# Edge attributes kept as two f32r parts, and the filters' first layer as one 60 x 384 product

## The chip, the cores and the metric

The kernel runs on one core of one Trainium2 chip. The metric is the device time of one execution in microseconds (us). Engines are named as in the profile: PE (TensorE, matmul), PEld (its weight loads), DVE (VectorE), ACT (ScalarE), POOL (GpSimd, which also writes the descriptors of the indirect DMAs) and SP (the queue that issues most direct DMAs).

## The reference

Two graph layers work on 1250 nodes of 512 values and 21250 edges; each adds its result to its input after a layer norm. The first one computes a filter for every edge from 20 edge attributes `f_ij`. That part matters here:

```python
h = shifted_softplus(f_ij @ Wf1 + bf1)      # (edges, 20) @ (20, 128) + 128
W = (h @ Wf2 + bf2) * rcut_ij[:, None]      # the kernel uses 512 of Wf2's columns
...                                         # products of W with gathered node rows
agg = jax.ops.segment_sum(x_ij, idx_i, num_segments=n)
```

The second is a graph convolution (two sparse products and three dense layers) over the same edges. It uses none of the edge attributes.

## The kernel before

The program has three stages, each a block in which every engine has its own instruction list; a stage begins when all engines have finished the one before.

**`prologue`** (to about 95 us) sorts the edges by source node and prepares data. Edge `e` sits on partition `e // 170` of 125 partitions. `REC` is a tile of 125 partitions with 170 records of 32 words (RW): 20 attributes, 4 factors (CO), the source's low bits (SRCL), a key (KEYS), the destination (DST), a one (ONE). ACT copies the attributes into it (L375, `move_attributes`), DVE writes the other fields (L513 to L517, L584, L585), and SP writes the tile to `rec_dram` (L317) once `s_moved` and `s_rec` say that it is complete. The sort's result, a list of record numbers by tile (`EIDX`), comes from 17 batches: DVE's `one_hots(n)` (L572 to L575), ACT's `scale_lanes(n)` (L370) and PE's `place(n)` (L630, L632), two batches in flight. POOL scales small weights (L467 to L471), then works out in a chain of small instructions where sums must be emptied (`blkt`, `bits`, `FLUSH`, `BLOCK`, L474 to L485), then clears the tiles `AT` and `AGG` (L489, L493). ACT clears three fifths of `AT` between batches (L402). The raw inputs lie in `AT` and `AGG` until then.

**`edge_loop`** (about 96 to 626 us) runs over 62 groups of three tiles of 128 edges (186 tiles), four groups in a ring of buffers. For a group, POOL gathers three sets of records (L753) and three of node rows (L759). PE turns the records (L1007, `turn`) into `psF`; ACT copies this to `fT` (L798, `attributes`); PE multiplies `fT` with the first layer's weights `wf1` into `psZ` (L1012, `z`): three products of 96 rows by 128 columns, since the 96 rows hold three tiles' records and each product's weights are zero in the other two's rows; the bias is the weights' row at ONE. ACT and DVE form the softplus (ACT L804, L806, L808, DVE L908), which is split into two f32r parts (`hu` L812 on ACT, `hr` L913 on DVE). For every tile PE makes the filter in `psW` (four products, L1016 to L1020), DVE multiplies it with the node's row (L931, L932, L935, `products`) and PE adds the results into `psA` and `psN` (L1030). When one of the 20 blocks of 64 nodes is complete, ACT and DVE empty `psA` and `psN` (L833, L835; L941 to L946).

The orders that matter are written out by hand. In `step`, ACT runs: softplus, `factors` for tile 0, `upper` (`hu`), `attributes` (`fT`), `factors` for tile 1, `begin_along` (L825), `factors` for tile 2. DVE runs: products of tile 0, `hots` (L894), `number` (L891), products of tile 1, `add_hidden` (L908), two keys (L899), `rest` (`hr`), products of tile 2, `end_along` (L922, which waits for `begin_along`), a key.

**`epilogue`** (about 626 us to the end) is dense work on the sums.

## Time and profile before

| | us |
|---|---|
| median of 3 runs | 777.47 (776.21 to 777.75) |
| the profiled execution's own time | 777.15 |
| its span, first to last instruction | 775.0 |
| PE busy / DVE busy | 677.8 / 605.7 |
| ACT busy / POOL busy | 506.7 / 427.4 |
| granted TensorE clock, mean over the span | 0.976 |

2.15 us of the profiled execution's time lie outside its span. The busy shares are averages over three stages with different limits, so the stages have to be read one by one.

### The profile page before, as it was taken

How to read it: one execution, taken by the hardware profiler on the slowest of the kernel's cores; microseconds unless marked ns; L12 is line 12 of the kernel's file. 1: busy time of each engine (PE TensorE's matmuls, PEld its weight loads, DVE VectorE, ACT ScalarE, POOL GpSimd, SP SyncE). 2: the span in 40 equal slices, each digit the busy share in tenths (PEclk: the TensorE clock that was granted, in tenths of full speed). 3: DMA queues.
4: the chain of work that ended last, by engine and by line, in shares of the span. 5: the costliest groups of instructions: out<-in, count | busy, mean ns of one | idle time of the engine just before them, and what ended most of it. 6: DMA issues, size and time to landing. Idle time of an engine off the chain costs nothing. (4 is left out here: it accounts for less than half of the span.)

```text
span 775.0 us, 19517 instructions
## 1 busy us (share of the span) xinstructions
PE 677.8 (87%) x5495; PEld 499.7 (64%) x5572; DVE 605.7 (78%) x1698; ACT 506.7 (65%) x1440; POOL 427.4 (55%) x464
## 2 busy tenths in 40 slices
PE   1578547999999999999999999999999988999997
PEld 0477525767777677777776777777777774884433
DVE  9989725888888889888888888889888849684003
ACT  0698535778878788787887778877877735271120
POOL 4183367777767777677777776776777306100000
PEclk9999958999999999999999999999999989999999
DMA  6543034565555554554545545546557836100003
GB/s 214 194 165 138 9 113 145 163 180 162 157 161 161 166 175 140 163 178 148 178 154 153 187 140 165 175 139 185 157 142 170 102 133 142 28 1 1 0 3 130
DMA packets 33293, 104.98 MB, mean 135 GB/s; under 512 B 7901, under 2 KB 14416, under 8 KB 33016
## 3 DMA queue, kind: packets, MB, share of 16 engines
q0 software_dynamic: 21024, 82.40, 36.6%
q1 hardware_dynamic: 11570, 21.83, 8.9%
q10 hardware_dynamic: 672, 0.43, 0.2%
q8 instruction: 13, 0.21, 0.1%
q14 instruction: 14, 0.11, 0.0%
HBM read 91.81 MB, written 9.54 MB: 131 GB/s over the span
## 5 line engine op out<-in xcount | busy, mean ns | idle before, releaser
L753 POOL DMA_INDIRECT loop_rec<-rec_dram,loop_stage x192 | 189.9, 989 | 98.1 <-issue 52.1
L818 ACT ACTIVATE loop_shot<-loop_hot,loop_rec 128x64 f32<-128x64 f32 x744 | 197.1, 337 | 25.6 <-DVE loop_hot L894 24.5
L1030 PE MATMUL loop_psA<-loop_prod,loop_shot 128*64 128x128 f32 x2604 | 205.0, 277 | 9.9 <-ACT loop_psA L835 6.2
L759 POOL DMA_INDIRECT loop_node<-node_dram,loop_rec x186 | 179.6, 965 | 59.5 <-issue 49.4
L1030 PEld LDWEIGHTS loop_psA<-loop_prod,loop_shot 128*64 128x64 f32 x2604 | 160.3, 137 | 61.2 <-issue 44.8
L922 DVE SCALAR_TENSOR_TENSOR loop_along<-loop_node,loop_rec,loop_along 128x128 f32<-128x128 f32 x372 | 103.1, 347 | 30.2 <-ACT loop_along L825 30.2
L935 DVE TENSOR_TENSOR loop_prod<-loop_psW,loop_node 128x384 f32<-128x384 f32 x186 | 102.0, 548 | 0.0
L931 DVE TENSOR_TENSOR loop_prod<-loop_psW,loop_node 128x256 f32<-128x256 f32 x186 | 78.2, 420 | 22.2 <-PE loop_psW L1020 15.3
L1016 PE MATMUL loop_psW<-bias,ones 128*128 128x512 f32 x186 | 89.5, 481 | 0.4
L1030 PE MATMUL loop_psA<-loop_prod,loop_hot 128*64 128x128 f32 x372 | 81.0, 300 | 0.0
L1030 PE MATMUL loop_psN<-loop_node,loop_khot 128*128 128x128 bf16 (+1 forms) x295 | 65.5, 282 | 12.6 <-issue 11.9
L1019 PE MATMUL loop_psW<-w2r,loop_hu 128*128 128x512 f32 x186 | 74.4, 400 | 0.0
L1018 PE MATMUL loop_psW<-w2u,loop_hu 128*128 128x512 f32 x186 | 74.1, 398 | 0.0
L1020 PE MATMUL loop_psW<-w2u,loop_hr 128*128 128x512 f32 x186 | 73.9, 398 | 0.0
L825 ACT ACTIVATE loop_along<-loop_node,loop_rec 128x128 f32<-128x128 f32 x186 | 60.4, 390 | 0.0
L1012 PEld LDWEIGHTS loop_psZ<-loop_fT,wf 96*128 96x128 f32 x372 | 52.4, 195 | 6.1 <-ACT loop_fT L798 0.7
L1012 PE MATMUL loop_psZ<-loop_fT,wf 96*128 96x128 f32 x372 | 53.0, 279 | 0.4 <-ACT loop_fT L798 0.4
L932 DVE TENSOR_TENSOR loop_prod<-loop_psW,loop_along 128x128 f32<-128x128 f32 x186 | 52.2, 281 | 0.0
L1016 PEld LDWEIGHTS loop_psW<-bias,ones 128*128 128x128 f32 x186 | 35.7, 192 | 24.0 <-issue 4.1
L899 DVE TENSOR_SCALAR loop_khot<-iotah,loop_rec 128x128 bf16<-128x128 f16 x186 | 50.9, 305 | 0.0
L812 ACT CAST loop_hu<-loop_hsum 128x384 fp32r<-128x384 f32 x62 | 31.5, 509 | 29.7 <-DVE loop_hsum L908 29.7
L913 DVE TENSOR_TENSOR loop_hr<-loop_hsum,loop_hu 128x384 fp32r<-128x384 f32 x62 | 35.3, 570 | 13.5 <-ACT loop_hu L812 12.1
(249 smaller groups left out, 1146.6 us busy)
## 6 DMA issues: line engine op xcount, KB each, us to landing
end_swap<-AT SPq DMA_DIRECT2D x2, 1600.0 KB, 13.6
loop_rec<-rec_dram,loop_stage POOLq DMA_INDIRECT x192, 2.7
loop_node<-node_dram,loop_rec POOLq DMA_INDIRECT x186
rec_dram<-sort_REC SPq DMA_DIRECT2D x1, 2656.2 KB
node_dram<-sort_X SPq DMA_DIRECT2D x10, 256.0 KB, 2.9
sort_X<-in_x_dram SPq DMA_DIRECT2D x1, 2304.0 KB
end_X<-in_x_dram SPq DMA_DIRECT2D x1, 2304.0 KB
out_dram<-end_YO SPq DMA_DIRECT2D x9, 256.0 KB, 2.0
```

The costliest lines, as they stand in the source:

```text
L753: pool.indirect_dma_start(out=rec[:, q, j, :], out_offset=None, in_=rec_dram, in_offset=bass.IndirectOffsetOnAxis(ap=stage[:, q, j:j + 1], ...
L759: pool.indirect_dma_start(out=node[:, q, j, :], out_offset=None, in_=node_dram, in_offset=bass.IndirectOffsetOnAxis(ap=rec[:, q, j, DST:DS ...
L818: last = act.activation(shot[:, p, j, c, :], hot[:, p, j, :], ACT.Copy, scale=rec[:, q, j, CO + c:CO + c + 1])
L922: last = dve.scalar_tensor_tensor(out=along[:, p, j, :], in0=node[:, q, j, C * (1 + i):C * (2 + i)], scalar=rec[:, q, j, CO + 1 + i:CO + 2 ...
L931: dve.tensor_tensor(prod[:, r, 0:2, :], psW[:, r, 0:2 * C].rearrange("p (k f) -> p k f", k=2), xs, ALU.mult)
L935: dve.tensor_tensor(prod[:, r, 3:6, :], wd, xv, ALU.mult).then_inc(prod_done, 1)
L1012: last = pe.matmul(psZ[:, P * j:P * (j + 1)], wf1[:, j, :], fT[:, :], start=True, stop=True)
L1016: pe.matmul(psW[:, r, :], ones3[:, :], bias3[:, :], start=True, stop=False)
L1018: pe.matmul(psW[:, r, :], hu[:, p, cols], w2u[:, :], start=False, stop=False)
L1019: pe.matmul(psW[:, r, :], hu[:, p, cols], w2r[:, :], start=False, stop=False)
L1020: pe.matmul(psW[:, r, :], hr[:, p, cols], w2u[:, :], start=False, stop=True).then_inc(w_ready, 1)
L1030: return pe.matmul(dst, left, right, start=False, stop=False, skip_group_check=True)
```

## The change

Records grow from 32 words to 68 (RW): words 0 to 19 and 40 to 59 hold the attributes rounded to f32r (the upper part), words 20 to 39 hold the rest that the rounding leaves. The order of the other fields is the same, and ONE is gone. The first layer's weights become one tile `wf3` of 60 rows: upper, upper, rest (`wfu`, `wfu`, `wfr`), so one product of 60 rows by 384 columns gives upper x upper + rest x upper + upper x rest. `turn` becomes three transposes, one for each tile, side by side in `psF`, and `fT` a tile of 60 x 384. The bias is added in the softplus (a bias for the absolute value, `max(z, -b)` in place of `max(z, 0)`), and what that leaves out goes through the second layer into `bias3` by one more product in the prologue.

In the prologue the upper part is written by ACT (the copy that was there), its second copy by POOL, and the rest by DVE. Some tiles move into `AT` and `AGG` to make room, so the clearing is cut differently: ACT clears AT[0:10] in two pieces, POOL AGG[0:15] and AT[16:20], and at the loop's start DVE clears AT[10:16] and ACT AGG[15:20].

```diff
-RW = 32
-CO, SRCL, KEYS, DST, ONE = 20, 24, 25, 27, 28
+FW = 3 * RBF
+CO, SRCL, KEYS, DST, RW = FW, FW + 4, FW + 5, FW + 6, FW + 8
...
         @block.sync
...
-            sp.wait_ge(s_moved, 2)
+            sp.wait_ge(s_moved, 4)
             sp.dma_start(rec_dram[1:E + 1, :].rearrange("(p c) w -> p c w", p=EP), REC[:, :, :]).then_inc(s_recs, 16)
             sp.dma_start(rec_dram[0:1, :], rec0[:, :]).then_inc(s_recs, 16)
+            sp.wait_ge(s_wf, 2)
+            for i, part in enumerate((wfu, wfu, wfr)):
+                sp.dma_start(wf3[RBF * i:RBF * (i + 1), :].bitcast(F32), part.bitcast(F32)).then_inc(s_wf3, 16)
...
         @block.scalar
...
             def move_attributes():
                 act.wait_ge(s_attr, 16)
-                act.copy(REC[:, :, 0:RBF], attr.rearrange("p (c w) -> p c w", w=RBF)).then_inc(s_moved, 1)
+                act.copy(REC[:, :, 2 * RBF:FW].bitcast(F32R), attr.rearrange("p (c w) -> p c w", w=RBF)).then_inc(s_moved, 1)
+                act.wait_ge(s_weights, 16 * 6)
+                act.copy(wfu, wfraw).then_inc(s_wf, 1)
...
             act.wait_ge(s_pos, 1)
-            act.wait_ge(s_moved, 1)
+            act.wait_ge(s_moved, 4)
             for n in range(9, BATCHES):
                 scale_lanes(n)
-                if n < 12:
+                if n < 11:
                     clear(AT, n - 9)
...
         @block.gpsimd
...
+            pool.wait_ge(s_wf, 1)
+            pool.tensor_tensor(wfr, wfraw, wfu, ALU.subtract).then_inc(s_wf, 1)
             pool.wait_ge(s_blkt, 1)
...
             pool.wait_ge(s_moved, 2)
+            pool.tensor_copy(REC[:, :, 0:RBF], REC[:, :, 2 * RBF:FW]).then_inc(s_moved, 1)
+            pool.wait_ge(s_moved, 4)
             pool.wait_ge(s_wtc, 4)
-            pool.memset(AT[:, 12:SB, :], 0.0).then_inc(s_cleared, 1)
             pool.wait_ge(s_gc, NB)
-            pool.wait_ge(s_bias, 3)
+            pool.wait_ge(s_bias, 4)
             pool.wait_ge(s_w2, 3)
-            pool.memset(AGG[:, :, :], 0.0).then_inc(s_cleared, 1)
+            pool.memset(AGG[:, 0:15, :], 0.0).then_inc(s_cleared, 1)
+            pool.wait_ge(s_wf3, 16 * 3)
+            pool.memset(AT[:, 16:SB, :], 0.0).then_inc(s_cleared, 1)
...
         @block.vector
...
-            for n in range(2, 7):
+            for n in range(2, 4):
+                one_hots(n)
+            dve.wait_ge(s_moved, 2)
+            dve.tensor_tensor(REC[:, :, RBF:2 * RBF].bitcast(F32R), attr.rearrange("p (c w) -> p c w", w=RBF),
+                              REC[:, :, 2 * RBF:FW].bitcast(F32R), ALU.subtract).then_inc(s_moved, 1)
+            for n in range(4, 7):
                 one_hots(n)
...
+            dve.tensor_tensor(bsum[0:33, :], bsum[0:33, :], psG[0:33, 0, :], ALU.add).then_inc(s_bias, 1)
...
         @block.tensor                      # in the prologue
...
+                    pe.matmul(psG[0:33, 0, :], bf1b[:, :], w2p, start=True, stop=True).then_inc(s_b1w, 1)
...
         @block.scalar                      # in the edge loop
...
-                act.copy(fT[:, :], psF[0:GT * RW, 0:P]).then_inc(fT_ready, 1)
+                act.copy(fT[:, :], psF[0:FW, 0:GT * P]).then_inc(fT_ready, 1)
...
-                act.activation(absz[:, :], psZ[:, 0:GT * P], ACT.Abs).then_inc(abs_done, 1)
+                act.activation(absz[:, :], psZ[:, 0:GT * P], ACT.Abs, bias=bf1c[:, 0:1]).then_inc(abs_done, 1)
...
         @block.tensor                      # in the edge loop
             def turn(q):
-                pe.transpose(psF[0:GT * RW, 0:P], rec[:, q, :, :].rearrange("p j w -> p (j w)"),
-                             ident[:, :]).then_inc(rec_turned, 1)
+                for j in range(GT):
+                    last = pe.transpose(psF[0:RW, P * j:P * (j + 1)], rec[:, q, j, :], ident[:, :])
+                last.then_inc(rec_turned, 1)
 
             def z():
-                for j in range(GT):
-                    last = pe.matmul(psZ[:, P * j:P * (j + 1)], wf1[:, j, :], fT[:, :], start=True, stop=True)
-                last.then_inc(z_ready, 1)
+                pe.matmul(psZ[:, 0:GT * P], wf3[:, :], fT[:, :], start=True, stop=True).then_inc(z_ready, 1)
...
```

The places where order and waits move are these. POOL's list in the prologue, before, from the last weight scaling to the clearing of `AT`:

```order
L471 TENSOR_SCALAR w2v<-w2v 128x128
L474 TENSOR_SCALAR sort_blkt<-sort_blkt 1x1 [waits sort_s_blkt,sort_p_chain]
...
L485 CAST BLOCK<-sort_blkt 1x187
L489 MEMSET AT 128x5120 [waits sort_s_moved,sort_s_wtc,sort_s_pos,sort_p_chain]
L493 MEMSET AGG 128x10240 [waits sort_s_w2,sort_s_bias,sort_s_gc]
```

The same stretch of POOL's list in the changed kernel:

```order
L491 TENSOR_SCALAR w2v<-w2v 128x128
L494 TENSOR_TENSOR AT<-AT 20x128 [waits sort_s_wf,sort_p_chain]
L496 TENSOR_SCALAR sort_blkt<-sort_blkt 1x1 [waits sort_s_blkt]
...
L507 CAST BLOCK<-sort_blkt 1x187
L510 COPY sort_REC<-sort_REC 125x170x20 [waits sort_s_moved,sort_s_pos,sort_p_chain]
L516 MEMSET AGG 128x7680 [waits sort_s_bias,sort_s_gc,sort_s_w2,sort_s_wtc,sort_s_moved]
L518 MEMSET AT 128x2560 [waits sort_s_wf3]
```

The chain from `blkt` to `BLOCK` now stands behind a subtraction that waits for ACT's `s_wf`, the copy inside `REC` stands behind the chain, and the last clearing waits for the DMAs into `wf3`. SP's list before, where it writes the records:

```order
L314 DMA node_dram<-sort_X 128x512 [waits sort_s_gc] x10
L317 DMA rec_dram<-sort_REC 125x5440 [waits sort_s_moved,sort_s_rec]
L318 DMA rec_dram<-sort_rec 1x32
L319 DMA b1c<-in_L_gnn_b_dram 128x1
```

and in the changed kernel:

```order
L326 DMA node_dram<-sort_X 128x512 [waits sort_s_gc] x10
L329 DMA rec_dram<-sort_REC 125x11560 [waits sort_s_moved,sort_s_rec]
L330 DMA rec_dram<-sort_rec 1x68
L333 DMA wf<-AT 20x128 [waits sort_s_wf]
L333 DMA wf<-AT 20x128 x2
L334 DMA b1c<-in_L_gnn_b_dram 128x1
```

The DMAs into `wf3` stand right behind the longer write. ACT's list in the loop, around `attributes`, before:

```order
L812 CAST loop_hu<-loop_hsum 128x384 [waits loop_h_added]
L798 COPY loop_fT<-loop_psF 96x128 [waits loop_z_ready,loop_rec_turned]
L818 ACTIVATE loop_shot<-loop_hot,loop_rec 128x64 [waits loop_hot_ready]
L818 ACTIVATE loop_shot<-loop_hot,loop_rec 128x64 x3
```

and in the changed kernel:

```order
L853 CAST loop_hu<-loop_hsum 128x384 [waits loop_h_added]
L839 CAST loop_fT<-loop_psF 60x384 [waits loop_z_ready,loop_rec_turned]
L859 ACTIVATE loop_shot<-loop_hot,loop_rec 128x64 [waits loop_hot_ready]
L859 ACTIVATE loop_shot<-loop_hot,loop_rec 128x64 x3
```

Nothing moves there; the copy stays between `hu` and the factors of tile 1, and has 384 columns in place of 128.

## Rows read from the trace of the kernel before

**Rows 1.** Timeline of the loop, PE, one group: start us, us, engine, line, operation
```profile
302.60 0.39 PE L1020 MATMUL loop_psW<-w2u,loop_hr 128*128 128x512 f32 x1
302.83 0.27 PE L1007 MATMUL loop_psF<-ident,loop_rec 128*96 128x128 f32 x1
303.08 0.32 PE L1030 MATMUL loop_psA<-loop_prod,loop_shot 128*64 128x128 f32 x1
...
307.75 0.83 PE L1012 MATMUL loop_psZ<-loop_fT,wf 96*128 96x128 f32 x6
308.52 0.32 PE L1030 MATMUL loop_psA<-loop_prod,loop_shot 128*64 128x128 f32 x1
```

**Rows 2.** Line L1007 (the turn) from 131 to 606 us: duration, first and last start
```profile
L1007 PE MATMUL loop_psF<-ident,loop_rec x59: 271/271/272, 131.2 to 605.5; 128*96 128x128 f32 x59
```

**Rows 3.** Timeline of the loop, DVE, from one softplus sum to the next
```profile
304.19 0.55 DVE L908 SCALAR_TENSOR_TENSOR loop_hsum<-loop_psZ,loop_logz 128x384 f32<-128x384 f32 x1
...
307.33 1.66 DVE L922 SCALAR_TENSOR_TENSOR loop_along<-loop_node,loop_rec,loop_along 128x128 f32<-128x128 f32 x6 [0.45 <-ACT loop_along L825]
...
311.02 0.42 DVE L931 TENSOR_TENSOR loop_prod<-loop_psW,loop_node 128x256 f32<-128x256 f32 x1 [0.45 <-PE loop_psW L1020]
...
312.02 0.55 DVE L908 SCALAR_TENSOR_TENSOR loop_hsum<-loop_psZ,loop_logz 128x384 f32<-128x384 f32 x1
```

**Rows 4.** Waits from 131 to 605 us, DVE: us in total, times, longest
```profile
DVE loop_along L922 <- ACT loop_along L825: 24.9, 57, 0.5
```

**Rows 5.** Timeline of the loop, DVE, a group in which sums are emptied
```profile
293.12 0.55 DVE L935 TENSOR_TENSOR loop_prod<-loop_psW,loop_node 128x384 f32<-128x384 f32 x1
...
295.44 0.34 DVE L894 TENSOR_TENSOR loop_hot<-iota,loop_rec 128x192 f32<-128x192 f32 x1
```

**Rows 6.** Timeline of the loop, ACT, around the copy to fT
```profile
305.20 0.26 ACT L798 COPY loop_fT<-loop_psF 96x128 f32<-96x128 f32 x1
305.36 1.06 ACT L818 ACTIVATE loop_shot<-loop_hot,loop_rec 128x64 f32<-128x64 f32 x4
...
308.62 0.49 ACT L804 ACTIVATE loop_absz<-loop_psZ 128x384 f32<-128x384 f32 x1 [0.37 <-PE loop_psZ L1012]
```

**Rows 7.** Stretches of the prologue: from:to, length, busy of PE, PEld, DVE, ACT, POOL, clock, DMA share, GB/s
```profile
70.00:78.00 8.00, 5.60 (x60) 4.93 (x60) 7.80 (x10) 7.55 (x6) 7.53 (x2) 1.00 0.30 125
79.00:80.00 1.00, 0.76 (x9) 0.79 (x10) 1.00 (x2) 1.00 (x2) 1.00 (x1) 1.00 0.05 18
```

**Rows 8.** Timeline of POOL in the prologue
```profile
38.80 0.55 POOL L470 TENSOR_SCALAR w2s<-w2s 128x128 f32<-128x128 f32 x1
39.41 1.10 POOL L471 TENSOR_SCALAR w2v<-w2v 128x128 f32<-128x128 f32 x1
40.59 0.45 POOL L474 TENSOR_SCALAR sort_blkt<-sort_blkt 1x1 f32<-1x1 f32 x1
...
56.44 0.93 POOL L485 CAST BLOCK<-sort_blkt 1x187 int32<-1x187 f32 x1
70.47 4.38 POOL L489 MEMSET AT<- 128x5120 f32 x1 [13.09 <-ACT wd3T L398]
```

**Rows 9.** Groups of POOL's instructions to 96 us: busy us, mean ns, idle before
```profile
L462 POOL TENSOR_TENSOR sort_sq<-sort_dirs 125x510 f32<-125x510 f32 x1 | 1.0, 1036 | 8.8 <-DMA sort_rcut<-in_edge_weight_dram 8.8
L463 POOL TENSOR_TENSOR sort_gain<-sort_sq 125x170 f32<-125x170 f32 x1 | 0.5, 478 | 0.1
```

**Rows 10.** Timeline of ACT in the prologue: the attribute copy, batch 9
```profile
53.30 3.02 ACT L375 COPY sort_REC<-AT 125x3400 f32<-125x3400 f32 x1
...
70.77 1.36 ACT L370 ACTIVATE sort_lpart<-sort_lhot,sort_partno 125x1280 bf16<-125x1280 bf16 x1 [0.45 <-DVE sort_lhot L572]
```

**Rows 11.** Timeline of DVE: one-hots beside POOL's scaling, then the stage's end
```profile
38.88 1.24 DVE L573 TENSOR_TENSOR sort_thot<-sort_steps,sort_tile 125x1920 bf16<-125x1920 bf16 x1
...
96.41 0.17 DVE L891 COPY loop_stage<-EIDX 128x3 uint32<-128x3 uint32 x1 [1.10 <-PEq L142]
```

**Rows 12.** Line L1543, DVE: a long f32 sum of two tiles in SBUF
```profile
L1543 DVE TENSOR_TENSOR end_X<-end_X,bd3r x1: 5427/5427/5427, 700.3 to 700.3; 128x5120 f32<-128x5120 f32 x1
```

More of the change, by code:

```diff
@@ L92, in gnn_kernel @@
         ones3 = keep("ones3", [P, P], F32R)
-        wf1 = keep("wf1", [GT * RW, GT, C], F32)
+        wf3 = keep("wf3", [FW, C], F32R)
+        bf1c = keep("bf1c", [P, 1], F32)
+        nbf1 = keep("nbf1", [P, 1], F32)
         w1s = keep("w1s", [P, 2, C], F32)
@@ L202, in prologue @@
         lhot = sb("lhot", [EP, 2, BC // 2, P, 2], BF16)
-        lpart = sb("lpart", [EP, 2, BC // 2, P, 2], BF16)
-        lcol = sb("lcol", [EP, 2, BC // 2, P, 2], BF16)
-        thot = sb("thot", [EP, 2, BC // 2, TW, 2], BF16)
+        last = AGG[0:EP, 15:SB, :].rearrange("p b d -> p (b d)").bitcast(BF16)
+        lpart, lcol = (last[:, 2 * BC * P * i:2 * BC * P * (i + 1)].rearrange("p (r k n i) -> p r k n i", r=2, k=BC // 2, i=2)
+                       for i in range(2))
+        thot = home[0:EP, 2 * EC * RBF:2 * EC * RBF + BC * TW].bitcast(BF16).rearrange(
+            "p (r k n i) -> p r k n i", r=2, k=BC // 2, i=2)
         eidf = sb("eidf", [P, NTX], F32)
@@ L208, in prologue @@
         w1raw = home[:, 3 * EC * RBF:3 * EC * RBF + D]
+        wfraw, wfu, wfr = (home[0:RBF, 3 * EC * RBF + 3 * D + C * i:3 * EC * RBF + 3 * D + C * (i + 1)] for i in range(3))
+        wfu, wfr = wfu.bitcast(F32R), wfr.bitcast(F32R)
+        bf1b = sb("bf1b", [P, 33], F32)
         w2raw = sb("w2raw", [SW, P], F32)
@@ L589, in _ @@
             dve.tensor_tensor(w2r[:, :], w2p, w2u[:, :], ALU.subtract).then_inc(s_w2, 1)
-            dve.wait_ge(s_bias, 2)
+            dve.wait_ge(s_b1w, 1)
+            dve.wait_ge(s_bias, 1)
+            dve.tensor_tensor(bsum[0:33, :], bsum[0:33, :], psG[0:33, 0, :], ALU.add).then_inc(s_bias, 1)
+            for n in range(7, 11):
+                one_hots(n)
+            dve.wait_ge(s_bias, 3)
             dve.tensor_tensor(bias3[32:33, :], bsum[32:33, :], bias3[32:33, :], ALU.subtract).then_inc(s_bias, 1)
-            for n in range(7, BATCHES):
+            for n in range(11, BATCHES):
                 one_hots(n)
@@ L868, in _ @@
             act.preload_act_table_set("natural_log_exp_and_others")
-            act.wait_ge(zeroed, 3)
+            act.activation(AGG[:, 15:SB, :].rearrange("p b d -> p (b d)"), spread(onesf[:, 0:1], 1, (SB - 15) * D), ACT.Copy,
+                           scale=0.0).then_inc(zeroed, 1)
+            act.wait_ge(zeroed, 4)
             act.wait_ge(rec_turned, 1)
```

57 lines of the change are left out of this document (35 added, 22 removed).

## The prediction

> **What bounds the kernel now.** I read first the tenths of busy time on the page, then the loop's timelines, then the end of the prologue. The three stages have different limits.
>
> In the loop PE's matmuls follow each other almost without a gap [rows 1]. The turn stands once in each group, so its first and last start give the mean period: (605.5 - 131.2) / 58 = 8.18 us [rows 2]. DVE is close behind. From one softplus sum to the next it took 312.02 - 304.19 = 7.83 us, of which about 0.5 went into waiting for PE's filter (0.45 idle, and a lost overlap); 7.3 are its own work and two waits for ACT, the larger one 0.45 before `end_along` [rows 3]. That wait is there in 57 of 58 groups [rows 4]. Emptying sums costs DVE more: from L935 to `hots` 2.32 us [rows 5] where the group of rows 3 needs 0.47, so 1.85 for each of the 20 blocks of nodes, in 62 groups, 0.60 a group. DVE's floor is 7.3 + 0.6 = 7.9 us: it has only 0.3 us to spare in a period of 8.18.
>
> The prologue ends with the last batch of the sort: after 1.10 us of barrier DVE starts the loop's first instruction at 96.41 [rows 11]. The write of the records is over by 79 to 80 us [rows 7], so it has some 15 us in hand. It moves 2.72 MB (125 x 170 x 32 words). In the stretch in which nothing else is on the DMA engines it runs at 125 GB/s with a share of 0.30, that is 5 of 16 engines [rows 7]. At that rate it takes 21.8 us, so it started at about 57, right after ACT's attribute copy had ended at 53.30 + 3.02 = 56.3 [rows 10].
>
> **The change, part by part.** *The products in the loop.* Six passes of `z` occupy PE from 307.75 to 308.52, 0.77 us. A 512-column f32r product takes 302.83 - 302.60 = 0.23, so 384 columns take 0.17 to 0.2. One transpose takes 0.25 [rows 1]; three of them 0.5 to 0.75, I take 0.48, since a part of the 0.25 is the load ahead of it. Net PE gains 0.77 - 0.19 - 0.23 = 0.35 us a group. Alone that would be 0.35 x 61 = 21 us, if PE stayed the bound.
>
> *The copy to `fT`.* From its start to ACT's next instruction it takes 0.16 us with 128 columns (0.26 long); a 384-column read of a PSUM tile is 0.49 long [rows 6]. So it grows by 0.23. Between `hu` and `begin_along` ACT has no idle time, and DVE waits for `begin_along` in nearly every group [rows 3, 4]: the 0.23 us lie on DVE's path, whose floor becomes 7.9 + 0.23 = 8.12. The loop then goes from 8.18 to 8.12 a group, with DVE as the bound: 61 x 0.06 = 4 us gained. Bounds: 21 gained (PE's gain whole), 14 lost (0.23 on top of today's period). I take 4, since the wait that the 0.23 lengthens is in the rows. POOL, which is busy for 55% of the span, has the same number of gathers. The biases as operands and the longer gather rows I cost at nothing: the first changes no column count, the second no instruction count.
>
> *The start of the records' write.* It now waits for four marks, three of them copies into `REC`.
> - ACT's copy ends at 56.3 as before.
> - DVE's subtraction has 3400 columns of two SBUF tiles. Such a sum of 5120 took 5.43 us [rows 12], so it takes 3.6 and ends at 59.95.
> - POOL's copy stands behind the whole `blkt` chain, which in turn stands behind `wfr`, which waits for ACT. `wfu` is there at about 56.5. POOL could then be done with `wfr` at 57.0; or it waits for DVE's subtraction and is done at 60.4. I take 60.4: a scaling of 128 columns took 0.55 us, and the next one, 1.10 with an end 0.4 us behind a DVE operation on two tiles [rows 8, 11]. The chain ran from 40.59 to 57.37, 16.8 us [rows 8]. Before, it lay beside the sort and nobody waited for it; now it ends at 77.2.
> - The copy itself, 3400 columns on POOL. A clearing of 5120 columns took 4.38, which would make it 2.9. Two POOL sums of 510 and 170 columns took 1.04 and 0.48 [rows 9], 1.64 ns a column, which makes it 5.8. I take 5.8, since they read SBUF as it does; a column may cost up to 2.0 ns, 6.9 in all.
>
> So the write is free at 77.2 + 5.8 = 83.0 us in place of 56.3. Bounds: 57.0 + 16.8 + 2.9 = 76.7 and 60.4 + 16.8 + 6.9 = 84.1, some more if DVE holds POOL up.
>
> The Trainium skill bears on the third point ("SBUF — State Buffer", Who interferes with whom): a DVE instruction with two SBUF inputs and a GpSimd instruction that reads SBUF exclude each other for the whole instruction. The trace agrees in the 1.10 us.
>
> *The write itself.* 125 x 170 x 68 words are 5.78 MB. It is still 125 rows, now of 46 KB. I take 45.7 us; at 125 GB/s 46.2; were its five engines never idle (0.30 raised to 5/16), 44.4. With 0.9 us from the mark to the first bytes [rows 7, 10] it ends at 83.0 + 0.9 + 45.7 = 129.6. The 0.9 is 79 - 21.8 = 57.2 less 56.3.
>
> The skill's rule here ("DMA: Bandwidth & Descriptors", Why a DMA increments its semaphore by 16 and not by 1): the number of engines is the largest one up to 16 that divides the slowest dimension, which for 125 rows is 5. The share of 0.30 agrees, and by that rule longer rows don't change it.
>
> *What stands behind it.* The DMAs into `wf3` are queued behind the write, partly on the same engines, and I put their landing 1.3 us later, at 130.9 (behind the old write the share is down to 0.05 within a us [rows 7]; bounds 0.5 and 3). Only then may POOL clear AT[16:20], half of the 4.38 us of L489 [rows 8]: 133.1. The barrier's 1.1 us give 134.2 for the loop's first instruction in place of 96.41: **+37.8 us**. All else in the prologue is hidden by this. The sort's batches from 9 on wait for the fourth mark too, at 83.0; from there they need 95.3 - 70.8 = 24.5 us as before [rows 10, 11], and are done at 107.5. Without the write that would be the end, +12.2. DVE's subtraction, the sum into `bsum` and the added product lie ahead of 83. The clearing by DVE and ACT at the loop's start (3840 and 2560 columns, 3.3 and 2.2 us at L489's 0.86 ns a column [rows 8]) lies beside the first gathers, which are issued ahead of it; uncovered it would cost 3.3 at most.
>
> Sum against the profiled execution's 777.15: 777.15 + 37.8 - 4 = 811. That execution is 0.3 us below the median of the runs shown.
>
> **The rivals.**
> 1. *The loop gains all that PE saves.* It speaks for it that PE has the fewest gaps and that a part of DVE's waits for ACT may vanish when `psZ` is ready earlier (ACT waits 0.37 us for it [rows 6]). Against it: DVE has 0.3 us to spare and loses 0.23 of them. 811 + 4 - 21 = 794.
> 2. *The loop gets slower.* ACT's 0.23 us come on top, because DVE's stall also delays the products that PE waits for: 811 + 4 + 14 = 829. Half of it gives 822.
> 3. *Faster than before: the records' write is spread over all 16 engines.* Were the longer rows cut otherwise, the write would take 45.7 x 5 / 16 = 14.3 us, with `wf3` and the clearing be done at 101.7, and the sort's 107.5 would end the prologue, +12.2. With PE's whole gain in the loop: 777.15 + 12.2 - 21 = 768. It decides when the loop's gain exceeds 12.2, that is 0.2 us a group. Against it: the rows' number, 125, is unchanged, and so is the shape of the transfer.
> 4. *The marks come early.* If POOL's chain is faster when other work surrounds it and its copy costs 2.9, the write starts at 76 or before: up to 7 us less, 804. This belongs to the main case's own range.
>
> **How the numbers follow.** Main case 0.70 (811, own range 802 to 818), rival 1 0.14, rival 2 0.08, rival 3 0.05, other 0.03. The range takes in rival 1 and the milder half of rival 2: 793 to 822. A measurement of this kernel tells about 0.2% from no change. Slower by more than that: the main case, rivals 1 and 2 and most of the rest, 0.94; faster 0.05; the same 0.01.
>
> **What would show it.** In the changed kernel's profile: a DMA share of about 0.3 for some 45 us up to about 130 us, with PE, DVE and ACT idle from about 108 on; POOL's `blkt` chain starting near 60 instead of 40.6, and its copy in `REC` ending near 83; the first gather near 134. In the loop: `z` as one instruction of 0.2 us, a mean distance of turns near 8.1, more idle time of PE before `psA` ended by DVE, and DVE's wait for `begin_along` near 0.7 instead of 0.45. The forecast is wrong if the write of the records ends before the sort does, or if the turns come every 7.8 us.

## The result and the profile after

| | before | after |
|---|---|---|
| device time, us, median (range) | 776.84 (775.71 to 777.75) | 818.82 (818.46 to 819.89) |
| span of the profiled execution, us | 775.0 | 816.7 |
| start of the loop's first instruction, us | 96.41 | 136.58 |
| mean distance of two turns in the loop, us | 8.18 | 8.27 |

The changed kernel takes 1.054 times as long (95% interval 1.052 to 1.056), 42.0 us more by the medians. The spans differ by 41.7 us. Of these 40.2 lie ahead of the loop. From the first to the last turn there are 506.8 us instead of 503.2, which is 3.6; the rest, with the loop's start and the stage behind it, is 2.1 us shorter. That rest is no effect of the change that can be told: from the last turn to the end it takes 169.6 us before, 167.1 after, and 172.0 in a kernel of the experiments in which only an order in the loop differs from before.

**The page.** From the page of the kernel after: each engine's busy time, then tenths in 40 slices of 20.4 us.

```profile
PE 687.6 (84%) x5388; PEld 469.9 (58%) x5388; DVE 611.2 (75%) x1700; ACT 526.7 (64%) x1441; POOL 437.7 (54%) x467
PE   1656530499999999999999999999999989899998
DVE  9978432378888888888888888888888868876003
POOL 4239502777776767767767777767767703400000
```

The seventh slice (122 to 143 us) is 0 for PE: a hole ahead of the loop. In the fourth and fifth slices (61 to 102 us) POOL goes from 9 to 5 tenths and DVE from 8 to 4.

**The chain that frees the record write.** POOL's timeline of the kernel after, the prologue (start, duration, engine, line, tile, and in brackets the idle time before it and what ended it).

```profile
55.55 3.70 POOL L494 TENSOR_TENSOR AT<-AT 20x128 fp32r<-20x128 f32 x1 [13.92 <-ACT AT L390]
59.23 0.80 POOL L496 TENSOR_SCALAR sort_blkt<-sort_blkt 1x1 f32<-1x1 f32 x1
...
62.34 18.05 POOL L501 TENSOR_SCALAR sort_bits<-sort_neq 1x16 f32<-1x16 f32 x12
80.48 3.29 POOL L505 TENSOR_TENSOR sort_bits<-sort_bits 1x16 f32<-1x16 f32 x11
...
84.38 3.02 POOL L510 COPY sort_REC<-sort_REC 125x3400 f32<-125x3400 f32 x1
87.45 6.50 POOL L516 MEMSET AGG<- 128x7680 f32 x1
133.28 2.23 POOL L518 MEMSET AT<- 128x2560 f32 x1 [39.32 <-DMA wf<-AT]
```

L494 is the subtraction that makes the low part of the filter weights, 20 rows by 128 columns. It takes 3.70 us, as long as DVE's subtraction beside it (55.24, 3.70 long); where it stands behind that one, in an experiment below, it takes 1.01. Then comes the `blkt` chain, from 59.23 to 84.3, 25.1 us; in the kernel before it took 16.8 [rows 8]. The copy into `REC` ends at 87.40. The last row is the consequence: 39 us of idle time until the small DMA behind the record write has landed.

**The write, and who stands still meanwhile.** Busy time by stretch, kernel after: us, busy time with instructions of PE, PEld, DVE, ACT and POOL, then the granted clock, the DMA share and GB/s.

```profile
60.00:80.00 20.00, 13.87 (x118) 11.64 (x118) 19.20 (x23) 11.64 (x15) 19.31 (x16) 0.84 0.01 1
120.00:130.00 10.00, 0.00 (x0) 0.00 (x0) 0.00 (x0) 0.00 (x0) 0.00 (x0) 0.50 0.33 139
130.00:131.00 1.00, 0.00 (x0) 0.00 (x0) 0.00 (x0) 0.00 (x0) 0.00 (x0) 0.50 0.11 46
```

From 60 to 80 the DMA engines have nothing to do. From 120 to 130 they alone work, at a share of 0.33, and no engine does anything; the granted clock falls to 0.50, which is 1.2 GHz. This answers to the share of 0.30 and the 125 GB/s in [rows 7]: a little more of both. The last line marks the end of the records' bytes, near 130.2. The small DMAs into `wf3` land 3 us later, at 133.3.

**The end of the prologue.** The timeline of the kernel after, DVE's instructions of the sort's end and the loop's start.

```profile
111.42 0.36 DVE L630 TENSOR_SCALAR sort_eidf<-sort_psE 128x192 f32<-128x192 f32 x1 [2.24 <-PE sort_psE L713]
111.81 0.36 DVE L631 TENSOR_TENSOR EIDX<-sort_psE,sort_eidf 128x192 uint32<-128x192 f32 x1
136.58 0.17 DVE L934 COPY loop_stage<-EIDX 128x3 uint32<-128x3 uint32 x1 [24.41 <-PEq L145]
```

The sort is done at 112.2. The loop starts 24.4 us later, and 40.2 us later than in [rows 11].

**The loop.** The turn (answers to [rows 2]; three instructions a group now), PE's timeline around the new `z`, and the instructions that carried terms of the sum.

```profile
L1052 PE MATMUL loop_psF<-ident,loop_rec x177: 270/272/275, 170.5 to 649.9; 128*68 128x128 f32 x177
```

```profile
340.67 0.39 PE L1062 MATMUL loop_psW<-w2r,loop_hu 128*128 128x512 f32 x1
340.90 0.40 PE L1063 MATMUL loop_psW<-w2u,loop_hr 128*128 128x512 f32 x1
341.22 0.44 PE L1056 MATMUL loop_psZ<-loop_fT,wf 60*128 60x384 f32 x1
341.60 0.32 PE L1073 MATMUL loop_psA<-loop_prod,loop_shot 128*64 128x128 f32 x1
```

```profile
L951 DVE SCALAR_TENSOR_TENSOR loop_hsum<-loop_psZ,nbf,loop_logz 128x384 f32<-128x384 f32 x58 | 35.2, 606 | 0.0
L845 ACT ACTIVATE loop_absz<-loop_psZ,bf1c 128x384 f32<-128x384 f32 x57 | 32.4, 568 | 0.5 <-issue 0.3
L839 ACT CAST loop_fT<-loop_psF 60x384 fp32r<-60x384 f32 x58 | 27.2, 468 | 0.0
L1056 PEld LDWEIGHTS loop_psZ<-loop_fT,wf 60*128 60x128 f32 x57 | 10.4, 183 | 20.7 <-issue 20.7
```

Products of 512 columns start 0.23 us apart (340.67, 340.90), so the next could start at 341.13. `z` starts at 341.22, and the product behind it only at 341.60: `z` occupies PE for 0.47 us. The last row of the block before tells why: the load of its weights is preceded by 0.36 us of idle time in each of 57 groups (20.7 us), for which the profile shows no releaser.

ACT's timeline around the copy to `fT` (answers to [rows 6]):

```profile
339.34 0.47 ACT L839 CAST loop_fT<-loop_psF 60x384 fp32r<-60x384 f32 x1
339.71 1.06 ACT L859 ACTIVATE loop_shot<-loop_hot,loop_rec 128x64 f32<-128x64 f32 x4
```

From its start to ACT's next instruction it takes 0.37 us, where it took 0.16.

Last, DVE's and PE's waits in the loop from 170 to 645 us (in total, times, longest).

```profile
DVE loop_along L965 <- ACT loop_along L866: 35.6, 56, 0.7
PE loop_psA L1073 <- DVE loop_prod L978: 10.0, 24, 0.9
```

DVE's wait for `begin_along` answers to [rows 4], where it was 24.9 us. PE's wait for DVE's products grew too: in a stretch of the same length it was 3.7 us before.

The distances of turns one by one say more than their mean. Before, 29 of the last 57 take 7.93 to 7.96 us, the shortest that there are; after, only 14 take the shortest, 7.84, and the others 8.1 and more. The shortest ones are PE's: the experiment with 68 rows, in which `z` costs PE 0.20 us less, takes 0.19 off them. So the loop alternates between groups that PE sets and longer ones.

### The profile page after: what moved, and what is told of

It is laid out like the page before. It is cut to its first block and busy times, and to the rows that moved or that the text cites. A ratio compares the mean times of both kernels' runs of the same rounds, so it can differ in the third digit from the quotient of the medians.

```text
span 816.7 us, 19232 instructions
## 1 busy us (share of the span) xinstructions
PE 687.6 (84%) x5388; PEld 469.9 (58%) x5388; DVE 611.2 (75%) x1700; ACT 526.7 (64%) x1441; POOL 437.7 (54%) x467
## 5 line engine op out<-in xcount | busy, mean ns | idle before, releaser
L1073 PE MATMUL loop_psN<-loop_node,loop_khot 128*128 128x512 bf16 x372 | 83.0, 305 | 1.7 <-DVE loop_psN L989 1.1
L665 PE MATMUL sort_psE<-AT,AGG 125*128 125x192 bf16 x170 | 34.7, 267 | 26.7 <-ACT AGG L383 15.7
L1357 PE MATMUL end_bank<-AT,AGG 128*128 128x512 f32 (+3 forms) x120 | 43.9, 523 | 0.9 <-ACT AGG L1482 0.5
L956 DVE TENSOR_TENSOR loop_hr<-loop_hsum,loop_hu 128x384 fp32r<-128x384 f32 x62 | 34.6, 558 | 12.9 <-ACT loop_hu L853 8.8
L942 DVE TENSOR_SCALAR loop_khot<-iotah,loop_rec 128x128 bf16<-128x128 f16 x186 | 43.5, 263 | 0.0
## 6 DMA issues: line engine op xcount, KB each, us to landing
rec_dram<-sort_REC SPq DMA_DIRECT2D x1, 5644.5 KB
```

Source lines behind the costliest of these rows:

```text
L1073: return pe.matmul(dst, left, right, start=False, stop=False, skip_group_check=True)
L1357: last = pe.matmul(banks[m][0:rows, 0:w], left[:, b, :], A[:, b, c0:c0 + w], start=(b == 0), stop=(b == NB - 1))
```

## The experiments

Theory from this profile: (1) the loss ahead of the loop is the mark of the record write at 87.4 plus a write by 5 DMA engines; (2) the mark is late because POOL's subtraction stands ahead of the `blkt` chain; (3) the loop lost its gain because the `fT` copy, and perhaps the bias operands, lie on the path through ACT and DVE, while PE's `z` is dearer than its columns. Rivals stand in the expectations. Line numbers of a kernel with more lines shift by up to four.

| kernel | median, us | ratio to before, 95% | loop starts | turns apart |
|---|---|---|---|---|
| after | 818.82 | 1.052 to 1.056 | 136.58 | 8.27 |
| write in two | 798.63 | 1.024 to 1.029 | 115.19 | 8.27 |
| POOL in another order | 797.43 | 1.022 to 1.028 | 113.86 | 8.27 |
| both | 789.62 | 1.013 to 1.020 | 103.82 | 8.27 |
| reciprocals between batches | 816.40 | 1.049 to 1.058 | 133.06 | 8.27 |
| `fT` first | 813.29 | 1.043 to 1.048 | 135.12 | 8.15 |
| 68 rows | 818.80 | 1.049 to 1.055 | 137.27 | 8.26 |
| no biases | 818.55 | 1.047 to 1.054 | 137.63 | 8.22 |
| `fT` first, 68 rows | 806.30 | 1.033 to 1.039 | 134.64 | 8.03 |
| `fT` first, 64 rows | 813.78 | 1.041 to 1.047 | 133.81 | 8.15 |
| all five edits | 769.75 | 0.987 to 0.992 | 103.63 | 8.03 |
| before, `fT` first | 776.03 | 0.995 to 1.001 | 94.94 | 8.19 |
| before, write in two | 779.29 | 0.999 to 1.002 | 97.15 | 8.18 |

The distances of turns are means over the last 57 of the loop's 61. The kernels that leave the prologue's order alone start the loop at 133.81 to 137.63 us, up to 3.8 us apart, for which see the chain's two courses below. So a gain of 2 or 3 us in the time is not told from this spread; the distances of turns are free of it.

### The write in two parts

```
-            sp.dma_start(rec_dram[1:E + 1, :].rearrange(...), REC[:, :, :]).then_inc(s_recs, 16)
+            records = rec_dram[1:E + 1, :].rearrange("(p c) w -> p c w", p=EP)
+            sp.dma_start(records[0:112], REC[0:112, :, :]).then_inc(s_recs, 16)
+            sp.dma_start(records[112:EP], REC[112:EP, :, :]).then_inc(s_recs, 16)
```

(The wait for `s_recs` goes from 32 to 48.)

> From the changed kernel: the record write (12,500 rows of 68 words, until now 125 partitions in one transfer) leaves as two transfers of 112 and 13 partitions. Theory (the write is slow because it is carried by 5 of the 16 DMA engines, 45.8 us from its mark to its landing): with 112 partitions over 16 engines the same bytes take about 14 to 18 us, so they land near 102 to 106, and what ends the prologue is then the sort, which finished at 111.8 in the changed kernel: first loop instruction near 114 to 118 instead of 136.6, total about 796 to 800. Rival (the longer rows themselves, 5.64 MB instead of 2.66 MB, set the time whatever the number of engines): landing stays near 130, total 817 to 819.

It took 20.2 us less than the changed kernel. In the stretches of this kernel the DMA share from 95 to 100 us is 1.02, at 382 GB/s, where the changed kernel has 0.35 and 139, and POOL's clearing starts 22 us earlier:

```profile
95.00:100.00 5.00, 4.32 (x36) 3.54 (x33) 3.62 (x5) 4.32 (x3) 0.05 (x1) 0.74 1.02 382
105.00:110.00 5.00, 3.77 (x40) 3.31 (x40) 5.00 (x7) 2.73 (x2) 0.00 (x0) 1.00 0.11 22
```

```profile
111.27 2.23 POOL L520 MEMSET AT<- 128x2560 f32 x1 [16.21 <-DMA wf<-AT]
115.19 0.17 DVE L936 COPY loop_stage<-EIDX 128x3 uint32<-128x3 uint32 x1 [1.93 <-PEq L145]
```

The number of engines was the cause, not the bytes (5.78 MB in 21250 records in both kernels; the expectation's 12,500 rows are a slip, and its 5.64 MB are the DMA view's 5644.5 KB). Nor was it that two transfers run side by side: the larger one alone carries 5057.5 of the 5644.5 KB. The share is the time that packets took, over 16 engines; as it can read 1.02, it does not count engines to the digit.

The records' bytes were over by 105 to 106, as expected (share 0.11 from 105 to 110). What came late are the small DMAs into `wf3` queued behind them: only at 111.27 may POOL clear, some 5 us after the last large bytes, and it is done at 113.5. The sort ends at 113.3, so both bounds now meet.

The same edit in the kernel before:

> From the kernel before: its record write (32 words in a row, 2.66 MB) in transfers of 112 and 13 partitions. Theory (there the write of 5 engines ended near 84, behind which the sort still ran to 95, so its slowness was hidden): no change, 776 to 779. Rival (the write held the start there too): up to 10 us faster.

No change (ratio 0.999 to 1.002). There the write was over by 79 to 80 [rows 7], not by 84 as this expectation says, and the sort hid it. The slow transfer was in both kernels; the change laid it bare.

### POOL's subtraction behind the chain

```
-            pool.wait_ge(s_wf, 1)
-            pool.tensor_tensor(wfr, wfraw, wfu, ALU.subtract).then_inc(s_wf, 1)
             pool.wait_ge(s_blkt, 1)
 ...
             pool.tensor_copy(REC[:, :, 0:RBF], REC[:, :, 2 * RBF:FW]).then_inc(s_moved, 1)
+            pool.wait_ge(s_wf, 1)
+            pool.tensor_tensor(wfr, wfraw, wfu, ALU.subtract).then_inc(s_wf, 1)
```

> From the changed kernel: GpSimd's subtraction for the low part of the filter weights moves behind the twelve bit instructions and the copy of the edge attributes into the records. Theory (the chain on GpSimd ends late because its first instruction waits for ScalarE's rounding and VectorE's subtraction until 59.2, and because it then runs beside VectorE's one-hots, 18.1 us for the twelve bits instead of 6.0): the bits run again at 41 to 57, the copy of the attributes ends near 60, the write's mark is near 63 instead of 87.5, it lands near 109, and the sort is no longer held at its batch 9: first loop instruction near 111 to 116 instead of 136.6, total 793 to 800. Rival (only the wait of 13.9 us at the first instruction counts, the bits are slow whatever their place because the rest of the prologue has changed): 12 to 14 us are won, total about 805.

21.4 us less. POOL's timeline of this kernel:

```profile
43.70 6.03 POOL L499 TENSOR_SCALAR sort_bits<-sort_neq 1x16 f32<-1x16 f32 x12
...
57.48 6.44 POOL L508 COPY sort_REC<-sort_REC 125x3400 f32<-125x3400 f32 x1 [2.17 <-ACT sort_REC L388]
110.56 2.23 POOL L518 MEMSET AT<- 128x2560 f32 x1 [19.12 <-DMA wf<-AT]
```

The twelve bits take 6.03 us again, so 18.05 came from the later place in the prologue. The rival, which had them slow in any place and the time at 805, is out. The mark is at 63.9 instead of 87.4; the write still takes 46.6 us to the clearing and still ends the prologue, behind a sort that is done at 106.0. The copy takes 6.44 us here, beside DVE's work, and took 3.02 in the changed kernel, where DVE stood still. It is no slower a copy, but a wait and a copy:

```profile
57.35 3.70 DVE L614 TENSOR_TENSOR sort_REC<-AT,sort_REC 125x3400 fp32r<-125x3400 f32 x1 [5.17 <-ACT sort_REC L388]
```

DVE's subtraction ends at 61.05, and the copy 2.9 us later, at 63.92.

### Both

> From the changed kernel: both edits of the prologue at once, the record write in transfers of 112 and 13 partitions and GpSimd's filter subtraction behind the copy of the attributes. If the write alone set the start of the loop in the split kernel, and the sort does now: mark near 64, landing near 80, so the sort's end (107 to 108) sets it; first loop instruction near 110 to 112, as in the kernel with the new order alone, total 793 to 797. Rival (the two gains add, 20.2 us and 21.4 us): 777, which would put the whole loss into the record write and its mark.

The loop starts at 103.82, and the time is 789.62: below the 793 to 797 expected, above the 777 of the rival. I had taken the start of the loop in the kernel with POOL's new order as the sort's bound, but there the clearing behind the write began 4.6 us after the sort's end (110.56 against 106.0). The sort itself ends 3.3 us earlier here, at 102.7; why is not shown (from 85 to 90 us the granted clock was 0.68 there and 1.00 here). Now the sort is the bound:

```profile
101.97 0.36 DVE L632 TENSOR_SCALAR sort_eidf<-sort_psE 128x192 f32<-128x192 f32 x1 [2.25 <-PE sort_psE L715]
103.82 0.17 DVE L936 COPY loop_stage<-EIDX 128x3 uint32<-128x3 uint32 x1 [1.10 <-PEq L145]
```

This leaves 7.4 us of the 40.2. They lie in the sort, beside which DVE and ACT have the change's added copies; that these are the cause was not tested. The two edits together win 29.2 by the medians, 32.8 by the start of the loop; apart they win 41.6, since each alone already meets the other bound.

### What holds the chain

In the changed kernel one of the twelve bits takes 10.46 us by itself:

```profile
L501 POOL TENSOR_SCALAR sort_bits<-sort_neq x12: 269/712/10463, 62.3 to 79.7; 1x16 f32<-1x16 f32 x12
```

(duration in ns, smallest, median and largest). One more kernel gives DVE an instruction with one operand after each of four batches:

```
             for n in range(7, 11):
                 one_hots(n)
+                dve.reciprocal(norm[:, :], gain[:, :])
```

> From the changed kernel: after each of the four batches of one-hots that VectorE runs from 69 to 80 us it takes a reciprocal of 125x170 elements (one operand from SBUF, 1.2 us, its result is read by nobody). In the changed kernel one of the twelve bit instructions of GpSimd, of 16 elements, lasts 10.46 us there, as long as VectorE goes on with two-operand instructions without a gap; in the kernel with GpSimd's new order the longest of the twelve is 1.02 us, although it too meets such instructions. Theory (what holds GpSimd is an unbroken row of two-operand instructions, and one with a single operand lets it in): the longest bit lasts 3 us or less, the twelve end before 74 instead of at 80.4, the record write's mark is some 6 us earlier, at 80 to 82, and the time is 811 to 814. Rival (the hold has nothing to do with the operands, so the bit lasts until VectorE waits): VectorE's row is 4.8 us longer, the bit lasts about 15 us, the mark is near 92 and the time near 823.

POOL's timeline and the bits in this kernel:

```profile
60.93 0.80 POOL L496 TENSOR_SCALAR sort_blkt<-sort_blkt 1x1 f32<-1x1 f32 x1
...
64.04 7.50 POOL L501 TENSOR_SCALAR sort_bits<-sort_neq 1x16 f32<-1x16 f32 x12
71.62 6.90 POOL L505 TENSOR_TENSOR sort_bits<-sort_bits 1x16 f32<-1x16 f32 x11
...
79.84 3.82 POOL L510 COPY sort_REC<-sort_REC 125x3400 f32<-125x3400 f32 x1
```

```profile
L501 POOL TENSOR_SCALAR sort_bits<-sort_neq x12: 270/673/1127, 64.0 to 71.3; 1x16 f32<-1x16 f32 x12
```

The mark comes at 83.7 instead of 87.4, though the chain started 1.7 us later. The median, 816.40, is 2.4 us less, but its range (815.3 to 822.5) takes in that of the changed kernel: neither the theory's 811 to 814 nor the rival's 823 came. And the long bit is not gone by the reciprocals: the bits end at 71.5, ahead of the first of them (74.01). The other kernels that leave this prologue alone show two courses. With `fT` first and 68 rows no bit takes longer than 1.13 us, but the eleven sums behind them, 0.24 us each in the changed kernel, have a median of 0.70, and the copy ends at 82.45 + 3.01 = 85.5; with 68 rows alone the bit of 10.45 us is back. All three kernels with `fT` first took the course without the long bit, and started the loop at 133.81 to 135.12, nearly as early as this one (133.06). So from the chain's start (59.2, 60.6, 60.9) to the copy's the time is 25.1 us with one long hold, 21.8 with all held a little, 18.9 with the reciprocals, and it was 16.8 in the kernel before.

What the reciprocals do show is the eleven sums of 16 elements, taken apart by what DVE does beside them: first from 74.2 to 75.1, beside a reciprocal, then from 75.2 to 77.9, beside products of two tiles.

```profile
L505 POOL TENSOR_TENSOR sort_bits<-sort_bits x3: 235/236/243, 74.2 to 74.9; 1x16 f32<-1x16 f32 x3
L505 POOL TENSOR_TENSOR sort_bits<-sort_bits x3: 703/801/1034, 75.2 to 77.2; 1x16 f32<-1x16 f32 x3
```

Beside one reciprocal of 1.20 us three sums run at their own 0.24 us each. Beside the products each sum lasts until 0.1 us after the end of the product that it meets, so one sum passes for each product. The operands are thus what holds POOL, and the rival is out. Which course an execution takes stays open: in the changed kernel one bit started at 69.22, 0.09 us ahead of DVE's row, and passed only at 79.68, when the row had its first gap.

### The `fT` copy ahead of ScalarE's upper half

```
-                    upper(p, s + 1)
                     if turn:
                         act.wait_ge(rec_turned, s + 3)
                         act.wait_ge(z_ready, s + 2)
                         attributes()
+                    upper(p, s + 1)
```

> From the changed kernel: ScalarE copies the turned attributes (fT) ahead of the upper half of its step, that is ahead of its wait for VectorE's hsum, instead of behind it. Theory (the longer fT copy lies on the path along -> VectorE, whose wait for the along copy is 35.6 us in the changed loop and 24.9 in the one before): the copy is hidden in a wait, VectorE's wait for along falls by 0.2 to 0.4 us per group, where VectorE bounds the group, and the loop gets 3 to 8 us shorter: 811 to 816. Rival (TensorE bounds the group and VectorE's wait is only slack, or the copy now waits for the turning and delays hu): no change or slower, 818 to 824.

5.5 us less by the medians, as the theory had it, and the loop bears it out: turns 8.15 instead of 8.27 us apart, 500.7 us from first to last where there were 506.8. The waits of this kernel in the same stretch:

```profile
DVE loop_along L965 <- ACT loop_along L866: 12.5, 45, 0.3
ACT loop_hu L853 <- DVE loop_hsum L951: 12.9, 41, 0.7
DVE loop_hr L956 <- ACT loop_hu L853: 16.3, 42, 0.8
```

DVE's wait for `begin_along` goes from 35.6 to 12.5 us, ACT's for `hsum` from 25.1 to 12.9; DVE's for `hu` grows from 7.9 to 16.3. The copy was on the path, and ACT had a wait in which it fits. Groups of the shortest distance are 30 of 57 again, where they were 14. The same edit in the kernel before:

> From the kernel before: ScalarE copies the turned attributes (96x128, 0.26 us) ahead of its upper half. Theory (the copy of fT lies on the path to VectorE in the changed kernel because it became 384 columns long): here VectorE's wait for along was 24.9 us, and a copy of 0.26 us moved away gives 2 to 4 us, 773 to 776. Rival (the short copy was no part of the path, only the long one): no change, 776 to 779.

776.03, ratio 0.995 to 1.001, turns 8.19 instead of 8.18: no change to be told. Half of the groups stood at PE's 7.93 us before and 33 of 57 do now, and the mean stays.

### 68 and 64 rows for the first layer

```
-        wf3 = keep("wf3", [FW, C], F32R)          (the same in fT and in its copy; POOL clears wf3 first, so its new rows are zero)
+        wf3 = keep("wf3", [RW, C], F32R)
```

> From the changed kernel: the filters' first layer takes 68 rows instead of 60 (the eight more rows of the turned records meet zero weights), nothing else. Theory (in the changed loop the weight load of the 60-row product and that of the product behind it start only when the streaming before them has ended, 0.36 us each, while those of 96 to 128 rows start ahead; this comes with the 60 rows): the weight load is hidden again, z costs TensorE about 0.2 instead of 0.47 us, the 21.4 us that TensorE's weight loads idle at this line fall to a few, and the loop becomes up to 0.27 x 59 = 16 us shorter where TensorE bounds, about half of the groups: total 808 to 815. Rival (the weight load is exposed for another reason, as the bitcast weights or the wait for fT): no change, 818 to 820.

The weight load was hidden, and the time didn't move: 818.80. The load and the timeline of this kernel:

```profile
L1057 PEld LDWEIGHTS loop_psZ<-loop_fT,wf 68*128 68x128 f32 x57 | 10.7, 188 | 2.5
```

```profile
341.13 0.39 PE L1064 MATMUL loop_psW<-w2u,loop_hr 128*128 128x512 f32 x1
341.36 0.34 PE L1057 MATMUL loop_psZ<-loop_fT,wf 68*128 68x384 f32 x1
341.63 0.32 PE L1074 MATMUL loop_psA<-loop_prod,loop_shot 128*64 128x128 f32 x1
```

`z` costs 0.27 instead of 0.47 us, but DVE's wait for `begin_along` stays (36.9 us) and PE's for DVE's products grows from 10.0 to 15.1. My 808 to 815 took it that PE sets half of the groups by itself, and it sets 14 of 57. The shortest groups did go from 7.84 to 7.65 us, and the next ones gave it back. So it was tried again with the path shortened:

> From the changed kernel: the turned attributes copied ahead of ScalarE's upper half and 68 rows for the filters' first layer, the prologue as it is. Turns stood 8.27 us apart in the changed kernel, 8.15 with the first edit alone, 8.26 with the second alone, 8.03 in the kernel with all five edits. Theory (the loop has two bounds, the path over ScalarE and VectorE and the product engine behind it, so the exposed weight load costs nothing until the path is shorter): 8.03 us again, 61 x 0.24 = 14.6 us less than the changed kernel, about 804. Rival (the 8.03 came from the prologue's edits): 8.15, 812 to 813.

806.30 us and turns 8.03 us apart, as in the kernel with all edits: 12.5 us below the changed kernel, where the two apart give 5.5 and 0.0. Then with 64 rows:

> As the kernel with the copied attributes first and 68 rows, but with 64 rows. 
```profile
L1057 PEld LDWEIGHTS loop_psZ<-loop_fT,wf 64*128 64x128 f32 x58 | 10.6, 183 | 21.1 <-issue 21.1
```

64 rows behave as 60 do, turns 8.15 apart, 813.78 us. Theory A holds: the limit lies between 64 and 68 rows.

### The bias operands

This kernel leaves the first layer's bias out of the softplus, so its result is not the reference's; only its time is read.

```
-                ... ACT.Abs, bias=bf1c[:, 0:1])          and   scalar=nbf1[:, 0:1], in1=logz
+                ... ACT.Abs)                              and   scalar=0.0, in1=logz
```

> From the changed kernel: the softplus of the filters' first layer works without its bias operands (the first layer's bias is left out of the softplus; this run is read for its time only). Theory A (an operand read from a column costs ScalarE's absolute value 0.08 us and VectorE's hsum 0.06 us, and both stand on the path from z to the messages): absz 565 to about 483 ns, hsum 606 to about 549 ns, the loop 2 to 6 us shorter, 812 to 817. Theory B (the two were longer for another reason, as contention): durations and total as in the changed kernel, 818 to 820.

```profile
L951 DVE SCALAR_TENSOR_TENSOR loop_hsum<-loop_psZ,loop_logz 128x384 f32<-128x384 f32 x58 | 31.7, 547 | 0.0
L845 ACT ACTIVATE loop_absz<-loop_psZ 128x384 f32<-128x384 f32 x57 | 27.1, 476 | 0.6 <-PE loop_psZ L1056 0.4 <-issue 0.3
```

The durations are those of theory A: 0.09 us on ACT and 0.06 on DVE belong to the operands. In the trace the loop is 2.6 us shorter from first to last turn (504.2 against 506.8), but the medians, 818.55 over a range of 813.5 to 819.0, don't show it. So the durations are shown, and a gain of up to 3 us in the time stays open. Without them the loop would still be 1 us longer than before, where moving the copy makes it 2.5 us shorter.

### All five edits

The write in two, POOL's order, `fT` first, 68 rows, and DVE's subtraction one batch of the sort later.

> From the changed kernel, five edits at once: the record write in 112 and 13 partitions, GpSimd's subtraction behind the copy of the attributes, the turned attributes copied ahead of ScalarE's upper half, 68 rows for the filters' first layer, and VectorE's subtraction for the third filter part after batch 4 instead of batch 3. Measured apart: minus 20.2, minus 21.4, minus 5.5 and 0.0 us. If the prologue's two gains overlap (the sort ends near 108) and the hidden weight load shows its 0.2 us a group once the path over ScalarE is shorter: 818.8 - 23 - 5.5 - 5 = about 785, with 778 to 790. If the prologue's gains add: 765 to 772, faster than the kernel before.

769.75 us, the fastest of all: 0.989 of the kernel before (0.987 to 0.992), some 8 us by the medians. The profiled execution, 773.92, was the slowest of its six, so its trace accounts for 2.8 us of them. The estimate of 785 was 15 us off in both places already named: the prologue (loop starts at 103.63, not near 111) and the loop (turns 8.03 apart). The result lies in the 765 to 772 written down for gains of the prologue that add, but they don't: that range was met by luck. The batch's move gave nothing (103.63 against 103.82). Against the kernel before it starts the loop 7.2 us later and has 494.0 us between first and last turn, where that has 503.2: the idea of the change, with the copy moved and 68 rows, is worth 9 us in the loop.

## Why the prediction was right or wrong

The time, 818.82, came 7.8 us above the 811 forecast and inside the range, though 0.8 above the main case's own 802 to 818. Of the difference 2.4 us lie ahead of the loop, 7.6 in the loop, and 2.1 less in the rest, for which the sum has no term. The mechanism ahead of the loop was right, with errors of size that partly cancel; the loop's term had the wrong sign.

- **The wait for POOL's mark: right in its cause, 4.4 us short.** `wfr` was held until DVE's subtraction was done: 59.2, forecast 60.4. The `blkt` chain behind it took 25.1 us where the sum has 16.8. This term failed most: I carried a duration from one place to another where DVE stood differently. The copy took 3.02 us, not 5.8, the lower of the two bounds, because DVE had run out of work. The mark came at 87.4 instead of 83.0.
- **The write and what stands behind it: right in cause, near in sum by two errors that cancel.** From the mark to the clearing by POOL 45.9 us passed, forecast 47.9 (83.0 to 130.9). The write ran at 139 GB/s, not 125, so its bytes were over 42.8 us after the mark, forecast 46.6; that beats even the lower bound of 44.4 for the write and the 0.9 ahead of it. The DMAs into `wf3` landed 3 us behind it, the upper bound, forecast 1.3. The clearing took 2.23, forecast 2.2, and the loop's first instruction followed 1.1 us later. It stood at 136.58 instead of 134.2: the loss was +40.2, forecast +37.8. That too few engines make it slow was shown by splitting it.
- **The sort as the next bound: 4.7 us short.** It ended at 112.2, forecast 107.5, and for the reason given, the fourth mark: 4.4 of the 4.7 are that mark's.
- **PE's gain in the loop: mis-sized.** The step "384 columns take 0.17 to 0.2" missed the weight load, which is exposed on both sides of a 60-row product: 0.47 us. The turns grew by 0.22 us where nothing waits (0.42 to the next product, from 0.20), forecast 0.23. Net PE gains 0.10 us in an undisturbed group (7.84 against 7.94), forecast 0.35.
- **The copy to `fT` on DVE's path: right in place, too small.** It took 0.37 us to the next instruction (339.34 to 339.71), growth 0.21, forecast 0.23. But the operands "at nothing" cost 0.15 us more on the same path, and DVE's wait grew by 10.7 us in all. The forecast of 8.12 became 8.27: 3.6 us lost instead of 4 gained. The step that failed is the single bound: the sum took one mean floor for DVE, 8.12, and let it replace PE's 8.18. The groups are of two kinds, and what the path over ACT and DVE lost pushed 15 of the 57 off PE's floor. With the copy moved the loop takes 500.7 us instead of 506.8, with 68 rows as well 492.9.
- **The rivals.** Rival 2 had the right direction for the loop, with 0.09 us a group in place of 0.23, and its reason, that PE then waits for the products, is seen in PE's wait of 10.0 us, from 3.7. Rival 1 needed PE as the bound, which it is in 14 of 57 groups; with `fT` first and 68 rows the loop's turns come every 8.03 us, still not the 7.83 of that rival. Rival 3 fell: the write ran at a share of 0.33. Rival 4 had the copy right (2.9 us) and the chain wrong: it became longer, not shorter.
- **What would show it.** The `blkt` chain starting near 60, the share near 0.3, the idle engines (from 112 on, forecast 108), PE's longer wait for DVE's products and a longest wait of 0.7 us for `begin_along` were there. The copy ended at 87.4, not near 83, and the first gather came at 137.2, not near 134; `z` took 0.44 and not 0.2 us; the turns did not come near 8.1.

## What to carry to other kernels

A wait added to a transfer is priced by the whole queue of the engine that gives the mark: here 20 rows of weights, put ahead of a chain that nobody had waited for, held the mark back by 23.5 us, and moving one instruction gave 21.4 us of the time back. A slow transfer that is hidden (5 of 16 engines) costs nothing until it grows, and then all at once; splitting 125 partitions into 112 and 13 made it 17 us long, and with the mark early too it was off the path. When a loop alternates between two bounds, edits to one of them must be tried together with edits to the other: 68 rows gave nothing alone and 7 us once the copy had moved.

## What the runs showed of the hardware

**A POOL instruction on 16 elements can be held for 10 us.** The stretch from 70 to 80 us of the kernel after:

```profile
70.00:80.00 10.00, 5.98 (x64) 5.28 (x61) 9.97 (x13) 4.51 (x7) 9.94 (x2) 0.97 0.00 0
```

DVE runs 13 instructions without a gap, nearly all on two SBUF tiles, and POOL has two in work for 9.94 us. The larger copy of 125x3400 elements took 3.02 us with DVE idle and 6.44 beside DVE's subtraction, 2.9 of them after that had ended. Sums of 16 elements took 0.24 us each beside a reciprocal of one tile and 0.70 to 1.03 beside products of two; and in the kernel after, a bit beside DVE's L622, whose second operand lies in PSUM, took 0.27. It goes the other way too: in the kernel with the reciprocals one of DVE's products of 0.82 us took 3.63 us while POOL's copy ran.

```profile
80.71 3.63 DVE L600 TENSOR_TENSOR AGG<-sort_lhot,sort_colno 125x1280 bf16<-125x1280 bf16 x1
```

The Trainium skill ("SBUF — State Buffer", Who interferes with whom) has the mechanism, an exclusive lock on the pair of ports that the two engines share; by that rule both directions of the trace agree. That a small instruction can miss its turn beside twelve of DVE's in a row, as here, is seen in four of the profiles and not explained.

**A product of 60 or 64 rows between products of 128 doesn't hide its weight load.** There are 0.36 us of idle time ahead of each load with 60 and 64 rows (20.7 and 21.1 us in 57 and 58 groups), 0.04 with 68 (2.5 us in 57), where the load itself takes 183 and 188 ns. The Trainium skill ("TensorE: Matmul & The Clock Gate", Step-by-step: what each phase is for) says that a load is pulled ahead of running products when their row groups don't conflict or when it goes to the background buffer, and that the number of rows doesn't matter for its time. The durations agree with the second part. The overlap depends on the rows here; which of the two conditions fails was not tried.

**An operand read from a column costs time on both engines**: 0.09 us for ACT's absolute value (568 against 476 ns) and 0.06 us for DVE's three-operand form (606 against 547 ns), at 384 columns.
